# Loading five float32 weight matrices in chunks and casting them on two engines in an RWKV and feed-forward kernel

**Profile.** The page is one execution under the profiler, slowest core; times in us unless marked ns, Lnnn a source line. Parts: engine busy times, 40 slices in busy tenths (PEclk is TensorE's granted clock), DMA queues, the critical chain, the costliest instruction groups (busy, mean ns, idle before and its releaser), DMA issues.

```text
span 2581.8 us, 42959 instructions; the slowest of 8 cores (2564.4 to 2581.8 us)
## 1 busy us (share of the span) xinstructions
PE 2218.9 (86%) x15635; PEld 1175.5 (46%) x15746; DVE 1577.2 (61%) x2645; ACT 854.8 (33%) x1438; POOL 452.9 (18%) x400
## 2 busy tenths in 40 slices
PE   2588888887777777874999999999999999999998
PEld 1355555555444444552444444444444444444443
DVE  4677777777878788774545454545555454545552
ACT  2255555554443334441212122221212122221210
POOL 0011111104667676662000000000000000000000
PEclk9788988889989889986999999999999999999999
DMA  9865555654565664449122312121222312121221
GB/s 176 161 180 180 170 158 172 172 164 120 165 170 165 175 181 138 146 134 299 38 62 53 70 41 70 42 70 43 68 55 59 70 42 70 42 70 41 70 50 49
DMA packets 300766, 284.05 MB, mean 110 GB/s; under 512 B 240912, under 2 KB 245264, under 8 KB 300560
## 3 DMA queue, kind: packets, MB, share of 16 engines
q1 hardware_dynamic: 262992, 155.46, 23.7%
q0 software_dynamic: 37568, 125.85, 17.7%
HBM read 184.79 MB, written 46.14 MB: 89 GB/s over the span
## 4 chain that ended last, share of the span: by engine, by line
PE 65%; DVE 9%; DMA 7%; issue 7%; ACT 4%; DVEq 2%; POOL 2%; SPq 2%; ACTq 1%; another core or an unknown queue 0%; POOLq 0%
PE ps L1193 29%; PE ps L1204 17%; PE ps L945 5%; PE ps L963 4%; DVE mix L642 2%; PE ps L1032 2%; PE ps L1050 2%; DMA x<-x 2%; SPq L264 1%; POOL neg L332 1%; PE ps L1112 1%; DVE vb L688 1%; DVE q L573 1%; DMA stg<-wdt 1%; PE ps L1115 1%
## 5 line engine op out<-in xcount | busy, mean ns | idle before, releaser
L1193 PE MATMUL ps<-wg_s,hqT 128*128 128x512 fp8e4 x2048 | 483.7, 379 | 4.0 <-DVE gu L878 2.0
L1193 PE MATMUL ps<-wu_s,hqT 128*128 128x512 fp8e4 x2048 | 483.8, 379 | 0.0
L533 ACT ACTIVATE sil<-ps,dqg 128x512 f32<-128x512 f32 x256 | 173.9, 686 | 886.1 <-PE ps L1193 885.5
L1204 PE MATMUL ps<-wd_s,gqT 128*128 128x512 fp8e4 x2048 | 448.9, 380 | 7.0 <-DMA gqT<-gqb 7.0
L878 DVE SCALAR_TENSOR_TENSOR gu<-ps,dqu,sil 128x512 f32<-128x512 f32 x256 | 191.9, 750 | 307.9 <-PE ps L1193 227.0
L332 POOL TENSOR_SCALAR neg<-stg,wsc 128x1024 bf16<-128x1024 f32 x96 | 290.2, 3023 | 232.4 <-DVE q L573 175.1
L1204 PEld LDWEIGHTS ps<-wd_s,gqT 128*128 128x128 bf16 x2048 | 200.6, 98 | 250.2 <-issue 9.7
L1193 PEld LDWEIGHTS ps<-wg_s,hqT 128*128 128x128 bf16 x2048 | 199.1, 98 | 249.6 <-issue 12.1
L1193 PEld LDWEIGHTS ps<-wu_s,hqT 128*128 128x128 bf16 x2048 | 200.4, 98 | 241.6
L642 DVE SCALAR_TENSOR_TENSOR mix<-dx,cf_s,xT 128x256 bf16<-128x256 bf16 x512 | 236.5, 515 | 2.9 <-PE ps L945 0.5
L905 DVE SCALAR_TENSOR_TENSOR x<-ps,dqd,x 128x1024 f32<-128x1024 f32 x32 | 41.1, 1284 | 248.1 <-PE ps L1204 248.1
(11 more groups left out here) (109 smaller groups left out, 2737.4 us busy)
## 6 DMA issues: line engine op xcount, KB each, us to landing
stg<-wgt POOLq DMA_DIRECT2D x64, 512.0 KB, 5.3
stg<-wut POOLq DMA_DIRECT2D x64, 512.0 KB, 5.4
stg<-wdt POOLq DMA_DIRECT2D x64, 512.0 KB, 4.9
xin<-x SPq DMA_DIRECT2D x32, 512.0 KB, 6.9
xres<-x SPq DMA_DIRECT2D x32, 512.0 KB, 6.2
x<-xres SPq DMA_DIRECT2D x32, 512.0 KB, 3.3
x<-x SPq DMA_DIRECT2D x32, 512.0 KB, 5.1
out<-x SPq DMA_DIRECT2D x32, 512.0 KB, 3.2
```

Source lines behind the costliest of these rows:

```text
L533: sc.activation(sil[fc % 2][:], bank(fc % 2), AF.Silu, scale=dqg[:, g % 2:g % 2 + 1]).then_inc(s_sil, 1)
L1193: i = t.matmul(bank(b), hqT[g % 2][:, kc, :], w[:, kc, fc * 512:(fc + 1) * 512], start=(kc == 0), stop=(kc == 7))
L1204: i = t.matmul(bank(4 + hf), gqT[:, kc, :], wd[:, kc, hf * 512:(hf + 1) * 512], start=(kc == 0), stop=(kc == 31))
```

**Old kernel.**

- time, median of 3 runs: 2579.86 us (2577.45 to 2599.24)
- the profiled execution's own time: 2583.38 us
- its span (slowest core, core 4): 2581.8 us; the eight cores 2564.4 to 2581.8 us
- TensorE matmul busy: 2218.9 us, 86% of the span
- VectorE busy: 1577.2 us, 61%
- ScalarE busy: 854.8 us, 33%
- GpSimd busy: 452.9 us, 18%
- DMA: 284.05 MB, mean 110 GB/s

**Task.**

```python
def _rwkv6(x, W_r, W_k, W_v, W_w, W_o, u, tm_r, tm_k, tm_v, tm_w, ln_w, ln_b):
    x_prev = jnp.concatenate([jnp.zeros_like(x[:, :1]), x[:, :-1]], axis=1)
    xr = tm_r * x + (1.0 - tm_r) * x_prev      # xk, xv, xw likewise
    r = jax.nn.sigmoid(xr @ W_r.T)
    k = xk @ W_k.T
    v = xv @ W_v.T
    w = -jax.nn.softplus(-(xw @ W_w.T)) - 0.0001
    def step(s, rkvw):
        r_t, k_t, v_t, w_t = rkvw
        bonus = jnp.exp(u + k_t)[..., :, None] * v_t[..., None, :]
        o_t = jnp.einsum('bhi,bhij->bhj', r_t, s + bonus)
        s = jnp.exp(w_t)[..., None] * s + k_t[..., :, None] * v_t[..., None, :]
        return (s, o_t)
    _, o = jax.lax.scan(step, s0, rkvw)
    o = (o - mu) * jax.lax.rsqrt(var + EPS) * ln_w + ln_b   # per head of 64
    return (o * r).reshape(b, t, d) @ W_o.T

x = x + _rwkv6(_layernorm(x), ...)
x = x + _ffn(_layernorm(x), w_gate, w_up, w_down)   # 4096 inner, weights to -1, 0, 1, activations to 8 bits
```

**Patch.** The five matrices come as 40 plain float32 chunks of 128 x 1024 (512 KB each) in the order w, r, k, v, o. They go through eight buffers: the four `stg`, the two `xres` and the two halves of `rr[1]`, all of which have another use only later. The first eight chunks are issued on SyncE's queue, right behind the first x; the other 32 by GpSimd, each after its buffer's previous chunk was cast. ScalarE casts 24 chunks (the odd ones of w and k, all of r and o), VectorE 8 (the even ones of w and k); VectorE centres the v chunks as before, but in pairs between the `ak_pair` calls of tile 0. The `stg` loads for the feed-forward weights and the `xres` load of tile 0 wait for the last casts.

```diff
--- before.py
+++ after.py
@@ -31,6 +31,9 @@
 QNT_TILES = [12, 12, 12, 12, 12, 12, 12, 12]
 Q0 = len(SUM_TILES)
 LAG = 2
+WLOAD = [(k, c) for k in "wrkvo" for c in range(8)]
+BY_ACT = [j for j, (k, c) in enumerate(WLOAD) if k in "ro" or (k in "wk" and c % 2)]
+BY_DVE = [j for j, (k, c) in enumerate(WLOAD) if k in "wk" and c % 2 == 0]
 
 
 def build():
@@ -94,6 +97,8 @@
             tt = A("tt", [128, 512], F32)
             on = A("on", [128, 8, 256], BF16)
             xr = [A("xres%d" % i, [128, 1024], F32) for i in range(2)]
+            wst = [t[:] for t in stg] + [t[:] for t in xr] + [
+                rr[1][:].rearrange("p a b -> p (a b)")[:, h * 1024:(h + 1) * 1024] for h in range(2)]
             bS = A("bS", [128, 32], F32)
             hinv = A("hinv", [128, 32], F32)
             ftr = A("ftr", [128, 8, 4], F32)
@@ -133,7 +138,9 @@
             return ps[:, b * 512:(b + k) * 512]
 
         q_c = [S("q_const%d" % i) for i in range(2)]
-        q_W = {k: S("q_W" + k) for k in "wrko"}
+        q_wst = [S("q_wst%d" % i) for i in range(NSTG + 4)]
+        q_ww = [S("q_ww%d" % i) for i in range(8)]
+        s_cw, v_cw = S("s_cw"), S("v_cw")
         q_stg = [S("q_stg%d" % i) for i in range(NSTG)]
         q_xin = [S("q_xin%d" % i) for i in range(2)]
         q_T = [S("q_T%d" % i) for i in range(2)]
@@ -175,6 +182,31 @@
             j, r = i // 32, i % 32
             return rows(d8_h, r) if j == 2 else block((g8_h, u8_h)[j], r)
 
+        def wbuf(j):
+            return wst[j % len(wst)]
+
+        def wsrc(j):
+            k, c = WLOAD[j]
+            return rows(wf_h[k], c)
+
+        def wdst(j):
+            k, c = WLOAD[j]
+            return W[k][:, c, :]
+
+        def wait_loaded(e, j):
+            if j < 8:
+                e.wait_ge(q_ww[j], 16)
+            else:
+                e.wait_ge(q_wst[j % len(wst)], 16 * len(range(j, 7, -len(wst))))
+
+        def wait_cast(e, j):
+            if j in BY_ACT:
+                e.wait_ge(s_cw, BY_ACT.index(j) + 1)
+            elif j in BY_DVE:
+                e.wait_ge(v_cw, BY_DVE.index(j) + 1)
+            else:
+                e.wait_ge(v_wv, WLOAD[j][1] + 1)
+
         def rows(h, g):
             return h[g * 128:(g + 1) * 128, :]
 
@@ -223,7 +255,10 @@
 
             def load_xres(n):
                 for g in range(2):
-                    if n >= 1:
+                    if n == 0:
+                        wait_cast(sy, 39)
+                        wait_cast(sy, 31)
+                    else:
                         sy.wait_ge(q_x1st[g], 16 * n)
                     sy.dma_start(out=xr[g][:], in_=rows(x_h, 2 * n + g)).then_inc(q_xres[g], 16)
 
@@ -264,6 +299,8 @@
                 sy.dma_start_transpose(out=gqT[:], in_=gqb[:]).then_inc(q_gT, 16)
 
             load_x(0)
+            for j in range(8):
+                sy.dma_start(out=wbuf(j), in_=wsrc(j)).then_inc(q_ww[j], 16)
             turn_x(0)
             load_x(1)
             turn_x(1)
@@ -319,14 +356,15 @@
 
             def sum_free(i):
                 if i < 0:
-                    gp.wait_ge(v_wv, 8 + i + 1)
+                    wait_cast(gp, 39)
+                    wait_cast(gp, 31)
                 elif i % 2:
                     gp.wait_ge(v_abs, i // 2 + 1)
                 else:
                     gp.wait_ge(s_abs, i // 2 + 1)
 
             def cut(i):
-                staged(8 + NCHUNK + i)
+                staged(NCHUNK + i)
                 if i >= NNEG:
                     gp.wait_ge(v_q8, i - NNEG + 1)
                 gp.tensor_scalar(neg[i % NNEG][:], stg[i % NSTG][:],
@@ -337,25 +375,20 @@
                 gp.wait_ge(v_q8, i + 1)
                 gp.dma_start(out=chunk_dst(i), in_=q8[i % 2][:]).then_inc(q_q8[i % 2], 16)
                 if i + NSTG < NCHUNK:
-                    stage(8 + NCHUNK + i + NSTG, chunk_src(i + NSTG))
-
-            gp.dma_start(out=W["w"][:], in_=wide(wf_h["w"])).then_inc(q_W["w"], 16)
-            gp.dma_start(out=W["r"][:], in_=wide(wf_h["r"])).then_inc(q_W["r"], 16)
-            for c in range(NSTG):
-                stage(c, rows(wf_h["v"], c))
-            gp.dma_start(out=W["k"][:], in_=wide(wf_h["k"])).then_inc(q_W["k"], 16)
-            for c in range(NSTG, 8):
-                gp.wait_ge(v_wv, c - NSTG + 1)
-                stage(c, rows(wf_h["v"], c))
-            gp.dma_start(out=W["o"][:], in_=wide(wf_h["o"])).then_inc(q_W["o"], 16)
+                    stage(NCHUNK + i + NSTG, chunk_src(i + NSTG))
+
+            for j in range(8, 40):
+                if j >= len(wst):
+                    wait_cast(gp, j - len(wst))
+                gp.dma_start(out=wbuf(j), in_=wsrc(j)).then_inc(q_wst[j % len(wst)], 16)
             for n in range(NT):
                 for i in sum_range(n):
                     sum_free(i - NSTG)
-                    stage(8 + i, chunk_src(i))
+                    stage(i, chunk_src(i))
                 if n == Q0:
                     for i in range(NSTG):
                         sum_free(NCHUNK - NSTG + i)
-                        stage(8 + NCHUNK + i, chunk_src(i))
+                        stage(NCHUNK + i, chunk_src(i))
                     gp.wait_ge(v_thr, 1)
                 a = sum(QNT_TILES[:max(n - Q0, 0)])
                 for i in range(a, a + qnt_count(n)):
@@ -374,10 +407,14 @@
             def sum_chunk(n):
                 i = sums[0]
                 if i in sum_range(n):
-                    sc.wait_ge(q_stg[i % NSTG], 16 * ((8 + i) // NSTG + 1))
+                    sc.wait_ge(q_stg[i % NSTG], 16 * (i // NSTG + 1))
                     sc.activation(stg[i % NSTG][:], stg[i % NSTG][:], AF.Abs,
                                   accum_out=acc[:, i:i + 1]).then_inc(s_abs, 1)
                     sums[0] += 2
+
+            def cast(j):
+                wait_loaded(sc, j)
+                sc.activation(wdst(j), wbuf(j), AF.Copy).then_inc(s_cw, 1)
 
             def ln_rstd(m):
                 sc.wait_ge(v_lnst, m + 1)
@@ -507,6 +544,9 @@
                         sum_chunk(n)
                     for u in range(4):
                         v_evac(m, u)
+                    if n < 0:
+                        for j in BY_ACT[16:24]:
+                            cast(j)
                     if m + 2 < NT:
                         ln_rstd(m + 2)
                         ln_apply(m + 2)
@@ -515,10 +555,16 @@
                 sc.wait_ge(q_c[i], 16)
             ln_rstd(0)
             ln_apply(0)
-            for i in range(8):
+            for j in BY_ACT[0:12]:
+                cast(j)
+            for i in range(4):
                 unit(0, i)
             ln_rstd(1)
             ln_apply(1)
+            for i in range(4, 8):
+                unit(0, i)
+            for j in BY_ACT[12:16]:
+                cast(j)
             part_b(-1)
             for n in range(NT):
                 part_a(n)
@@ -553,7 +599,7 @@
             def sum_chunk(n):
                 i = sums[0]
                 if i in sum_range(n):
...
                     v.tensor_reduce(acc[:, i:i + 1], stg[i % NSTG][:], axis=AX.X, op=ALU.add,
                                     apply_absolute_value=True).then_inc(v_abs, 1)
                     sums[0] += 2
@@ -575,10 +621,15 @@
                                        ).then_inc(v_q8, 1)
                 qn[0] += 1
 
-            def center_v():
-                for c in range(8):
-                    v.wait_ge(q_stg[c % NSTG], 16 * (c // NSTG + 1))
-                    w3 = stg[c % NSTG][:].rearrange("p (h j) -> p h j", j=64)
+            def cast(j):
+                wait_loaded(v, j)
+                v.tensor_copy(wdst(j), wbuf(j)).then_inc(v_cw, 1)
+
+            def center_v(a, b):
+                for c in range(a, b):
+                    j = 24 + c
+                    wait_loaded(v, j)
+                    w3 = wbuf(j).rearrange("p (h j) -> p h j", j=64)
                     v.reduce_sum(vsum[:, c % 2, :], w3, axis=AX.X)
                     v.drain()
                     v.scalar_tensor_tensor(W["v"][:, c, :].rearrange("p (h j) -> p h j", j=64),
@@ -801,6 +852,8 @@
                     if n == NT - 1:
                         if c == 2:
                             h_quant(0)
+                        if c == 0:
+                            v.wait_ge(v_q8, NCHUNK)
                         if c % 2 == 0:
                             stats2(c // 2)
                         else:
@@ -813,6 +866,8 @@
                 m = n + 1
                 if m < NT:
                     ak_pair(m, 0)
+                if n < 0:
+                    center_v(0, 2)
                 if n >= 0:
                     norm1(n, 3)
                     norm2(n, 3)
@@ -822,6 +877,8 @@
                     q_chunk(n)
                     for p in range(1, 4):
                         ak_pair(m, p)
+                        if n < 0:
+                            center_v(2 * p, 2 * p + 2)
                         q_chunk(n)
                     factors()
                     b_copy(m)
@@ -854,6 +911,8 @@
```

(17 more changed lines are left out.)

**Forecast.** The prediction took the first 116 us as bound by weight arrivals; casts and centrings in series would replace most waiting, with the first state at 113.5 against 115.83 us, gaining 2 to 3 us: 2,577 us, between 2,563 and 2,587 us.

**After the run.** Run time went up by 1.1%.

In ten runs each, the changed kernel took 2613.14 us in the median and the kernel before 2586.15 us. Two of the changed kernel's runs and three of the kernel before's fell in a slower state of the chip; the others have medians of 2610.2 and 2581.7 us, and their ratio is 1.0109 with a 95% interval from 1.0080 to 1.0137. The change costs about 28 us. The profiled execution took 2609.76 us.

A forecast was written before the change was run, and what follows sets the result against it.

The forecast's parts named there:

- The start of tile 0: In tile 0, r and k products stop waiting 5.99 and 10.35 us for weights; first k pair at about 61 us.
- From the first k pair to the state: In tile 0, pairs, centrings, v products, Wo casts and mix run from about 61 us to the state at 113.5 us.
- Pairs and centrings: On VectorE, four pairs of some 2.3 us and eight centrings at 2.43 us each end at about 90 us.
- The v products and their evacuations: After the last centred chunk, these take some 8 us, to 98 us.
- the Wo casts: ScalarE casts Wo before the normalisation of tile 2, 8 x 1.19 = 9.5 us, to 107.5 us.
- the rest: The mix, the bonus products and the rest before the state take about 6 us, giving 113.5 us.
- The casts themselves: ScalarE gets 24 chunk casts at 1.19 us, 28 us in all; VectorE gets 8, about 10 us.
- The way to slower that the prediction named: Chunks waiting for buffers pay landing latency every turn: first k pair 12 us later, 2,588 us; slower by over 1%: 0.03.
- The arrival of the weights: At the start, a converted weight takes about 22 us to land, so five nearly fill the first 116 us.

**Why the prediction was wrong.**

The prediction was 2,577 us, 2 to 3 us less than before; the change costs about 28 us. The main cause, worth a little over half of it: GpSimd's float32 chunks now flow beside the two DMA transposes of tile 0's normalised x and delay them. The transposes land at 46.2 us instead of 25.6 us (medians over the cores), and dx, the difference of neighbouring tokens from which all mixes of tile 0 are made, waits for them. With GpSimd's chunks held back until the transposes had landed, and nothing else changed, dx started at 25.0 us, the first state, with which tile 0's recurrence begins, came at 126.2 instead of 135.7 us (114.9 in the kernel before), and the ratio to the kernel before fell from 1.0109 (1.0080 to 1.0137) to 1.0050 (1.0029 to 1.0072).

The rest is mostly the place of the casts in the engines' lists. With ScalarE's casts of Wo moved behind the normalisation of tile 2 as well, the state came at 118.7 us. With the w and r evacuations and the bias of tile 1 also put ahead of casts that had stood before them, it came at 114.1 us, and the ratio was 1.0013 (0.9991 to 1.0036). These two steps are read from the timelines; the intervals of their ratios overlap.

In the changed kernel the first state, tile 1 and the end come 20.8, 21.3 and 22.0 us later than before (medians over the cores of one execution). The median of the runs, which takes the slowest core of each, moved by 28 us, and the difference was not traced.

Point by point:

- **The start of tile 0.** The prediction reasoned that r and k stop waiting for weights and put the first k pair at about 61 us, 29 us before the kernel before. This is the step that failed: it gave no term to the transposes that feed tile 0's mixes, and did not ask what the new traffic does to them. VectorE began the first pair at 81.8 us, 20.8 us late; with the transposes in time it began at 72.6 us. In the kernel before the transposes ran in a gap of GpSimd's queue: Ww landed at 23.7 us, and the next transfer, of the whole Wr, was issued at 24.01 us, 21.35 us after Ww's issue had ended. Small chunks are not held up so: with four Wv chunks put ahead of Wr, GpSimd issued them from 2.65 us on. The changed kernel fills the gap from 14.43 us on with chunks.
- **That such traffic is enough** was shown in the kernel before: with four of its Wv chunks issued ahead of Wr, so that these and then Wr itself flowed beside the transposes, and SyncE's queue untouched, dx started at 48.0 us. The rival that the transposes were slow because eight chunks stood ahead of them on SyncE's queue fell with the run that held GpSimd's chunks back, where these eight were still ahead. Issuing them on ScalarE's queue gave a dx of 33.0 us, which does not part the two, since it also moved the transposes' issue and what flowed beside them.
- **Why late transposes cost so much here.** With the four Wv chunks ahead of Wr the kernel before took only 1.0019 (0.9998 to 1.0039) of its time: there, from dx to the state, 69.8 us were enough when dx was late (48.0 to 117.8 us) against 89.2 us when it was early, because VectorE had to centre the last Wv chunks at about 90 us anyhow. The changed kernel takes 89.4 us from dx to the state, and in this stretch no engine waits for a chunk of weights: casts, pairs and centrings stand in series. The change took away the wait that used to hide the transposes.
- **The first k pair without that delay.** Even with the transposes in time it came at 72.6 us, not at 61. ScalarE casts Wr before it evacuates w (first at 45.0 us). The last mixes of tile 0 wait for the w products, tile 1's bias stands behind these mixes and the Wk casts, and r's evacuations stand behind the normalisation that needs the bias. With these orders changed as well, and Wo cast later, the first pair came at 66.9 us. There the r products still waited 9.7 us and the k products 7.0 us for casts; what would bring the last 6 us stays open. The prediction had named that ScalarE's casts stand ahead of the evacuations, but gave them too little.
- **From the first k pair to the state** the prediction came close, in part by luck: it gave 52.5 us (61 to 113.5), and the changed kernel takes 53.9 us (81.8 to 135.7). Pairs and centrings took 29.5 us against 29, at 2.44 us a centring. The v products and their evacuations took 10.0 us against 8 and the Wo casts 7.7 us against 9.5, two errors that cancel; the rest took 6.7 us against 6. The Wo casts held the normalisation of tile 2 up, as the prediction had it, and VectorE idled 6.17 us for it.
- **The casts themselves** were priced too high: ScalarE's took 1.06 us, or 0.99 in a row, against 1.19, VectorE's 0.69 us against about 1.25. That changed little, since their arrival and their order counted.
- **The way to slower that the prediction named**, a first k pair 12 us late through landing latencies at 2,588 us, had the place right and the size too small: the pair came 20.8 us late, and holding GpSimd's chunks back until the transposes had landed took back 9.2 us of it.
- **The arrival of the weights.** The prediction took the conversion for what makes them late: 22 us for each converting transfer. Counted in matrices, the first 60 us brought 3.0 in the changed kernel and 3.2 in the kernel before, so nothing was gained there. The changed kernel's chunks also wait for buffers, so no run shows what the conversion alone costs.

**What to carry to other kernels.**

When transfers are sped up or freed to start early, look at what else is on the DMA engines in that stretch, small transposes on the path above all: here the two took 7 us from first issue to landing in a gap and 31 us beside a full stream of chunks. A wait that is removed may have been hiding another; before counting its length as gain, ask what the next thing to end on that path is, and how late it may become. And casts put on an engine that runs its list in order belong behind whatever can already run: a cast of a chunk that has not landed stops everything after it.

**What the hardware showed that was not expected.**

Beside a full queue a DMA transpose moves far less than half of the bytes. The two transposes of tile 0 moved 1874 packets on their queue in 4 us when nearly alone; with GpSimd's queue full they moved 856 in 10 us, 0.21 MB beside 2.40 MB, about 1.3 packets for each of the other queue. In another run, with eight chunks moved to ScalarE's queue, they passed nearly alone although chunks of GpSimd were in flight, so the turns are not always equal. The Trainium skill, page "DMA: Bandwidth & Descriptors", section "Queues, rings and completion order", says that each DMA engine takes turns between the queues that have work, a whole packet at a time. The changed kernel's trace agrees, with near equal counts of packets on the two queues. Whether the packets of the profile are the packets that the Trainium skill means, no run shows.

SyncE is held up too: issuing the two transposes took it 16.43 us in the changed kernel against 4.69 us before and 7.41 us with GpSimd's chunks held back.

The rate that the profile gives for a converting transfer misleads. In the first 60 us the DMA engines moved 15.45 MB (258 GB/s) in the changed kernel and 10.70 MB (178 GB/s) before, nearly always busy in both. But a converting transfer is counted by the bfloat16 bytes that it writes: Ww as 2048 KB, where the same matrix in float32 chunks is eight times 512 KB. Counted in matrices, the changed kernel's 60 us brought Ww, Wr and Wk, 3.0 matrices; before they brought Ww, Wr, half of Wv and some 0.7 of Wk, 3.2 matrices (an estimate: GpSimd's queue moved 7.81 MB, of which Ww, Wr and four chunks of Wv are 6.29). The weights did not arrive faster.
